# Causal attention with its openings overlapped, and one maximum over two heads where the keys are at most 512

### What does this kernel compute?

```python
xn = _layernorm(x, ln_gamma, ln_beta)
q = proj(Wq) / math.sqrt(DH)
k = proj(Wk)
v = proj(Wv)
scores = jnp.einsum('bhid,bhjd->bhij', q, k)
dist = jnp.clip(i[:, None] - i[None, :], 0, MAX_REL)
scores = scores + rel[:, dist][None]
scores = jnp.where(causal[None, None], scores, -jnp.inf)
attn = jax.nn.softmax(scores, axis=-1)
y = jnp.einsum('bhij,bhjd->bhid', attn, v)
```

### Which lines change?

The split and the value product move into the attention's phase, and the split goes in two pieces: the first 512 tokens, whose parts are stored and loaded for the first quad at once, and the other 1536, which follow. The stacks are no longer cleared; the products use only the 72 or 75 rows that hold data. The bias tables of the first attention are computed by GpSimd in the expert phase of the mixture ahead of it, and those of the first two quads are loaded there. An event over at most 512 keys covers two heads, which gives 336 events, of which 44 run before the first step of scan B.

```diff
-def operands(nc, wv, xn, qk, drams, v):
...
-def near_tables(nc, c, io):
...
+class NearTables:
...
+    def program(self, block, loaded, step, stored, near_loaded):
+        @block.sync
+        def _(sp):
+            sp.dma_start(rel[:], io["rel"]).then_inc(loaded, 16)
+            sp.wait_ge(step, 9)
+            sp.dma_start(io["s_ext"].rearrange("a h k n -> h a k n"), parts[:]).then_inc(stored, 16)
+            sp.wait_ge(stored, 16)
+            for q in range(2):
+                near_loads(sp, io["s_ext"], self.near_a, self.near_b, q, near_loaded)
+            sp.wait_ge(near_loaded, 48 * 16)
+        @block.gpsimd
+        def _(pool):
...
-M_ROW = 96
+M_ROW = 9 * DH
...
+def block_width(i, s):
+    return min(P * (i + 1), (s + 1) * 2 * GW) - s * 2 * GW
...
-            blocks = [("block", q, g, h, i, s) for i in range(4 * g, 4 * g + 4) for h in range(4)
-                      for s in range(1 + (i >= 8))]
+            blocks = []
+            for i in range(4 * g, 4 * g + 4):
+                for s in range(1 + (i >= 8)):
+                    heads = 2 if block_width(i, s) <= GW else 1
+                    blocks += [("block", q, g, h, heads, i, s) for h in range(0, 4, heads)]
...
+        pieces = (slice(0, GW), slice(GW, T))
...
-                sp.wait_ge(q_cleared, 1)
-                load(0)
+                for a in range(2):
+                    sp.dma_start(ks[M_ROW:M_ROW + 3, a].rearrange("p h t -> p (h t)"),
+                                 io["c_ones"]).then_inc(ones_in, 16)
+                store_parts(0)
+                sp.wait_ge(stored, 6 * 16)
+                load_q(sp, 0, pieces[0], first_loaded)
+                store_parts(1)
+                sp.wait_ge(stored, 12 * 16)
+                load_q(sp, 0, pieces[1], loaded_even)
+                load_k(sp, 0, pieces[1], loaded_even)
...
-                pe.wait_ge(k_cleared, 2)
+                for t in range(NT):
+                    m = pe.matmul(v_ps(t // 4)[:, t % 4 * P:(t % 4 + 1) * P], xn[:, t * P:(t + 1) * P], wv[:],
+                                  start=True, stop=True)
...
+                round_off(0, 0)
+                round_off(0, 1)
+                round_rest(0, 0)
+                round_rest(0, 1)
+                round_off(1, 0)
+                round_off(1, 1)
+                act.wait_ge(stored, 6 * 16)
+                load_k(act, 0, pieces[0], first_loaded)
+                act.wait_ge(v_ones, 1)
+                for g in range(NG):
+                    store_v(g)
+                round_rest(1, 0)
+                round_rest(1, 1)
...
-                    dve.tensor_reduce(mx[:, h, i, s:s + 1], a_ps[:, u % 2, 0:width], AX.X,
+                    scores = a_ps[:, u % 2, :].rearrange("p (h n) -> p h n", h=heads)
+                    dve.tensor_reduce(mx[:, h:h + heads, i, s], scores[:, :, 0:width], AX.X,
...
                 for u in range(EVENTS_FIRST):
+                    if u == 6:
+                        last_part(1, 0)
+                        last_part(1, 1)
                     event(u)
```

More of the change, by code:

```diff
@@ L437, in _, with experts @@
                     dve.tensor_tensor(x[:, group(g)], x[:, group(g)], tmp[:], ALU.add).then_inc(summed, 2)
-def experts(nc, c, w, xn, x):
+def experts(nc, c, w, xn, x, beside=None):
     with ExitStack() as ctx:
@@ L526, in experts @@
             yp = ctx3.enter_context(on_chip(nc.psum_tensor, "moe_y", [P, 2, GW], F32))
-            with phase(nc, "up_ready", "silu_done", "gated", "h_ready", "down", "summed") as (
-                    block, up_ready, silu_done, gated, h_ready, down, summed):
+            with phase(nc, "up_ready", "silu_done", "gated", "h_ready", "down", "summed", "nt_loaded", "nt_step",
+                       "nt_stored", "near_loaded") as (
+                    block, up_ready, silu_done, gated, h_ready, down, summed, nt_loaded, nt_step, nt_stored,
+                    near_loaded):
+                if beside is not None:
+                    beside.program(block, nt_loaded, nt_step, nt_stored, near_loaded)
                 @block.tensor
@@ L694, with near_loads, __init__, then @@
-M_ROW = 96
+def near_loads(sp, e, near_a, near_b, q, loaded):
+    for h in range(4):
+        for part in range(3):
+            for k, dst in ((1, near_a), (0, near_b)):
+                row = e[part, 4 * q + h, k, 0:2 * P]
+                skew = bass.AP(row.tensor, row.offset, [[1, P], [1, 2 * P]])
+                sp.dma_start(dst[:, q % 2, h, part, :], skew).then_inc(loaded, 16)
+class NearTables:
+    def __init__(self, nc, ctx, io, near_a, near_b):
+        self.io, self.near_a, self.near_b = io, near_a, near_b
+        n = 3 * P
+        self.rel = ctx.enter_context(on_chip(nc.sbuf_tensor, "nt_rel", [H, 2, P + 1], F32))
+        self.ext = ctx.enter_context(on_chip(nc.sbuf_tensor, "nt_ext", [H, 2, n], F32))
+        self.rest = ctx.enter_context(on_chip(nc.sbuf_tensor, "nt_rest", [H, 2, n], F32))
+        self.parts = ctx.enter_context(on_chip(nc.sbuf_tensor, "nt_parts", [H, 3, 2, n], BF16))
+    def program(self, block, loaded, step, stored, near_loaded):
+        n = 3 * P
+        io, rel, ext, rest, parts = self.io, self.rel, self.ext, self.rest, self.parts
+        @block.sync
[9 more added lines that the diff above has]
+        def _(pool):
+            k = 0
+            def then(ins):
+                nonlocal k
+                k += 1
+                ins.then_inc(step, 1)
+                pool.wait_ge(step, k)
+            then(pool.memset(ext[:], 0.0))
+            then(pool.memset(ext[:, 0, 0:P - 1], NEG))
+            then(pool.memset(ext[:, 1, 2 * P:n], NEG))
+            pool.wait_ge(loaded, 16)
+            then(pool.tensor_scalar(ext[:, 0, P - 1:2 * P], rel[:, 0, :], rel[:, 0, P:P + 1], None, ALU.subtract))
+            then(pool.tensor_scalar(ext[:, 1, P - 1:2 * P], rel[:, 1, :], rel[:, 0, P:P + 1], None, ALU.subtract))
+            then(pool.tensor_copy(parts[:, 0], ext[:]))
+            then(pool.tensor_tensor(rest[:], ext[:], parts[:, 0], ALU.subtract))
+            then(pool.tensor_copy(parts[:, 1], rest[:]))
+            then(pool.tensor_tensor(parts[:, 2], rest[:], parts[:, 1], ALU.subtract))
@@ L735, with causal_attention @@
 EVENTS_FIRST = EVENTS_BY[0]
-def causal_attention(nc, c, io, v, ot, near):
+def causal_attention(nc, c, io, wv, xn, qk, rest, v, ot, pt, near):
     n_near = 3 if near else 1
@@ L747, in causal_attention @@
         ks = sb("ca_k", [P, 2, 4, T], BF16)
-        pt = sb("ca_p", [P, 3, 4, GW])
+        parts = sb("ca_parts", [P, 2, 3, T], BF16)
         mx = sb("ca_mx", [P, 4, NT, 2])
         negm = sb("ca_negm", [P, 4, 4])
-        rest = sb("ca_rest", [P, 4, 4])
+        m_rest = sb("ca_m_rest", [P, 4, 4])
         mp = sb("ca_mp", [P, 3, 4, 4], BF16)
@@ L754, in causal_attention @@
         if near:
-            near_a = sb("ca_near_a", [P, 2, 4, 3, 2 * P], BF16)
-            near_b = sb("ca_near_b", [P, 2, 4, 3, 2 * P], BF16)
+            near_a, near_b = near
         a_ps = ctx.enter_context(on_chip(nc.psum_tensor, "ca_a", [P, 2, 2 * GW], F32))
@@ L759, in causal_attention @@
         o_ps = ctx.enter_context(on_chip(nc.psum_tensor, "ca_o", [P, GW], F32))
-        loads = 18 + 1 + (24 if near else 0)
-        with phase(nc, "q_cleared", "k_cleared", "loaded_even", "loaded_odd", "event_ready", "event_done", "combined",
+        loads = 18 + (24 if near else 0)
+        pieces = (slice(0, GW), slice(GW, T))
+        with phase(nc, "ones_in", "v_ones", "rounded", "left", "stored", "v_projected", "v_stored",
+                   "first_loaded", "loaded_even", "loaded_odd", "event_ready", "event_done", "combined",
                    "m_placed_even", "m_placed_odd", "b_scored", "b_exp", "b_out",
                    "o_stored", "mstep", "mx_cleared") as (
-                block, q_cleared, k_cleared, loaded_even, loaded_odd, event_ready, event_done, combined, m_placed_even, m_placed_odd, b_scored, b_exp, b_out, o_stored, mstep, mx_cleared):
+                block, ones_in, v_ones, rounded, left, stored, v_projected, v_stored, first_loaded,
+                loaded_even, loaded_odd, event_ready, event_done, combined, m_placed_even, m_placed_odd, b_scored, b_exp, b_out, o_stored, mstep, mx_cleared):
             loaded = (loaded_even, loaded_odd)
@@ L767, in causal_attention, with v_ps, loaded_all, load_parts @@
             nb = 4 * len(STEPS_B)
-            def clear(eng, b, a):
-                return eng.memset(b[:, a].rearrange("p h t -> p (h t)").bitcast(F32), 0.0)
-            def load_parts(eng, q, dst, src, of):
+            def v_ps(g):
+                return s_ps[:, g, :] if g < 3 else o_ps[:]
+            def loaded_all(q):
+                return 16 * (18 if q < 2 else 18 + loads)
+            def load_parts(eng, q, dst, src, of, cols, sem):
                 for a in range(3):
@@ L776, in load_parts @@
                         r = (3 * a + b) * DH
[L777 to L781, removed]
```

(164 more changed lines are left out.)

9 lines of the change are left out of this document (2 added, 7 removed).

### What does the profiler show before the change?

How to read it: one execution, slowest core, us unless ns; L and a number is a source line. 1 busy time by engine, 2 the same in 40 slices (tenths; PEclk the granted TensorE clock), 3 DMA queues, 4 the chain that set the end, 5 groups by cost and what they waited for, 6 DMA issues and landing times. The chain is left out here.

```text
span 6086.6 us, 183144 instructions
## 1 busy us (share of the span) xinstructions
PE 5421.1 (89%) x75696; PEld 3109.7 (51%) x75696; DVE 4368.6 (72%) x6366; ACT 3654.9 (60%) x6882; POOL 2441.3 (40%) x1788
## 2 busy tenths in 40 slices
PE   8766999757998999999999995889799999999998
PEld 5423444322333666666666662333366666666665
DVE  4346656247774888888888885777488888888886
ACT  1221555332665777777777771456577777777776
POOL 3000000010001766666666661000376666667664
PEclk8888999887999999999999997899899999999999
DMA  0003110011011333333333221120133333232332
GB/s 13 11 27 49 28 28 2 8 34 24 17 17 44 79 83 79 85 79 80 86 74 92 74 66 56 17 26 8 59 86 78 84 79 91 70 90 73 86 76 57
DMA packets 216425, 336.96 MB, mean 55 GB/s; under 512 B 48628, under 2 KB 92532, under 8 KB 214548
## 3 DMA queue, kind: packets, MB, share of 16 engines
q1 hardware_dynamic: 203008, 294.03, 20.8%
q10 hardware_dynamic: 12600, 31.33, 2.1%
HBM read 81.25 MB, written 10.56 MB: 15 GB/s over the span
## 5 line engine op out<-in xcount | busy, mean ns | idle before, releaser
L939 ACT ACTIVATE ca_p<-ca_s 128x512 f32<-128x512 f32 (+3 forms) x1920 | 911.9, 533 | 925.0 <-PE ca_s L843 602.3
L962 DVE TENSOR_REDUCE ca_mx<-ca_a 128x1 f32<-128x1024 f32 (+7 forms) x1152 | 1013.4, 910 | 486.1 <-PE ca_a L843 296.6
L1736 POOL TENSOR_TENSOR ll_tm<-ll_raw,ll_tab 128x512 f32<-128x512 f32 x768 | 1113.7, 1460 | 598.6 <-ACT ll_raw L1416 594.0
L1724 POOL TENSOR_TENSOR ll_rp<-ll_rp,ll_tm 128x512 f32<-128x512 f32 x768 | 1043.4, 1359 | 439.7 <-DVE ll_rp L1584 407.0
L1183 PE MATMUL ll_proj<-l_qkv,ll_xs 128*128 128x512 f32 x2304 | 1177.0, 608 | 18.3 <-DMA ll_xs<-l_xa 16.2
L1584 DVE TENSOR_TENSOR ll_rp<-ll_raw,ll_tab 128x512 f32<-128x512 f32 x768 | 822.2, 1071 | 0.1
L867 PE MATMUL ca_a<-ca_k,ca_q 128*128 128x512 bf16 (+3 forms) x1920 | 576.5, 369 | 213.0 <-DMA ca_q<-c_zero 82.1
L1615 DVE TENSOR_TENSOR ll_rp<-ll_rp,ll_rn 128x512 f32<-128x512 f32 x768 | 600.0, 821 | 65.8 <-ACT ll_rn L1485 64.3
L899 PE MATMUL ca_s<-ca_q,ca_k 128*128 128x512 bf16 (+3 forms) x1920 | 577.9, 353 | 42.8 <-DMA ca_q<-ca_mt 31.7
L1594 DVE TENSOR_REDUCE ll_ss<-ll_sq 128x8 f32<-128x512 f32 x768 | 519.4, 676 | 9.9 <-ACT ll_sq L1407 9.9
L1183 PEld LDWEIGHTS ll_proj<-l_qkv,ll_xs 128*128 128x128 f32 x2304 | 379.1, 191 | 274.0 <-issue 182.6
(11 more groups left out here) (230 smaller groups left out, 8578.5 us busy)
## 6 DMA issues: line engine op xcount, KB each, us to landing
ll_vw<-ll_vn SPq DMA_DIRECT2D x1152, 132.0 KB
ll_vw<-ll_vn SPq DMA_DIRECT2D x768, 66.0 KB
l_qkv<-l_qkv ACTq DMA_DIRECT2D x30, 512.0 KB
ca_q<-s_q SPq DMA_DIRECT2D x108, 128.0 KB
ll_xs<-l_xa SPq DMA_DIRECT2D x384, 32.0 KB, 2.0
lf_xs<-l_xb SPq DMA_DIRECT2D x96, 128.0 KB
ca_k<-s_k SPq DMA_DIRECT2D x81, 128.0 KB
l_wo<-l_wo ACTq DMA_DIRECT2D x10, 512.0 KB
```

The source lines that it names most:

```text
L939: act.activation(pt[:, s % 3, h, off:GW], s_ps[:, k % 3, off:GW], ACT.Exp).then_inc(b_exp, 1)
L962: dve.tensor_reduce(mx[:, h, i, s:s + 1], a_ps[:, u % 2, 0:width], AX.X, ALU.max).then_inc(event_done, 1)
L1724: pool.tensor_tensor(rp[:, par, i, :], rp[:, par, i, :], tm[:, i % 2, :], ALU.add).then_inc(rotated, 1)
L1736: pool.tensor_tensor(t, r, w.to_broadcast([P, 8, 2, LD // 2]), ALU.mult).then_inc(scaled_sin, 1)
```

### How fast was the old version?

| | |
|---|---|
| median of 3 (lowest to highest) | 6074.93 us (6067.15 to 6086.91) |
| profiled execution: its time, its span | 6088.4 us, 6086.6 us |
| TensorE, VectorE, ScalarE, GpSimd busy, share of the span | 89%, 72%, 60%, 40% |
| first attention: first rounding, first maximum, first exponential | 422.2, 485.2, 557.8 us |
| second attention: first rounding, first maximum | 1334.3, 1384.1 us |
| L962, maxima of scan A | 1152 instructions, 1013.4 us busy, 910 ns each |
| first mixture, expert phase: first gate product to last weighted sum | 297 to about 375 us |

### Faster or slower?

About level: a run takes 0.46% less time than it did.

| | before | after |
|---|---|---|
| median of 13 runs each, measured together | 6081.37 us | 6052.45 us (6030.14 to 6074.6) |
| ratio, 95% interval | | 0.9954 (0.9941 to 0.9967) |
| span of the profiled execution | 6086.6 us | 6048.9 us |
| first rounding to first exponential, three attentions | 135.6, 122.8, 118.1 | 103.7, 97.5, 91.0 |
| first to last exponential (scan B) | 562.1, 457.8, 469.6 | 581.4, 481.6, 475.9 |

The openings gave 84.3 us, of 93 that were forecast; scan B took 49.4 us of them back. The difference, 34.9 us, is nearly all of the 37.7 us between the two spans.

The account below looks back on a forecast made before the run. Attention between openings was taken as bound by TensorE, each opening as a chain paced by VectorE; 31 + 19 + 19 = 69 us net from openings plus 6 from paired maxima, 75 off 6075, gave 6000 us, range 5955 to 6045.

Parts of the forecast that it names:

- What bounds: Attention between its openings: bound by TensorE, 190.6 of 200 us busy at full clock, VectorE only 153.
- The openings: Start of each attention: scan B starts 39 us earlier in the first attention, 27 us earlier in each other.
- The first maximum: In an attention's opening: comes some 16 us after the first rounding instead of 63.
- the load's end: In the opening, load for the other 1536 tokens: ends near 50 us after the first rounding, by estimate.
- The maxima left before scan B: End of the opening: 36 events left, about 46 us, so scan B starts near 96 us.
- The moved work: From opening into TensorE's full stretch: about 14 wide blocks of scan A, some 8 us each attention.
- The paired maximum: VectorE's maxima: each pair saves 148 ns, 64 times per attention; counted as 2 us per attention.
- The tables in the mixture: Expert phase of the mixture: tables should fit beside 78 us of expert work; nothing charged.
- The way to the other side: Late second load, cold TensorE, table loads outlasting experts: 25 us lost per opening, 25 in mixture; about 6100 us; slower 0.05.

### Why was the prediction wrong in size?

The prediction was 6000 us (5955 to 6045) from a sum of 75 us off; measured were 6052 us and 29 us off. The direction was right.

**What bounds.** Scan B, from the first to the last exponential of an attention, was taken to be bound by TensorE at full clock, so that the maxima moved into it would cost only their own time: the sum allowed it 18 us more in the three attentions together (24 for moved work, less 6 for paired maxima). This is the step that failed. Scan B grew by 49.4 us, because TensorE runs more of it at 1.2 GHz, the lower of its two clocks: the granted clock there was 0.99, 0.99 and 0.98 of full speed in the three attentions before, and 0.97, 0.94 and 0.95 after; TensorE was busy 71.3 us more there and idle 21.9 us less. Two things meet. TensorE stands until VectorE has copied a finished output group out of the accumulator, up to 2.72 us with the new list of maxima (1.25 us before), and the clock falls behind such a wait; and its products over 72 and 75 rows, where the kernel before had 128, bring the clock back slowly. With the copy put ahead of the maxima, and nothing else changed, scan B was 68.3 us shorter and the kernel took 5977.99 us, ratio 0.9832 to the kernel before. With the products over all 128 rows, and the waits of 2.8 us left in place, scan B was 57.2 us shorter and the kernel took 5989.81 us, ratio 0.9871. Either ingredient taken away gives back 50 to 75 us; both together were not tried.

How much of this is due to the new list alone stays open. With the old list in the changed kernel the waits for the copy are at most 1.24 us and scan B has the products of the kernel before, yet it was 29.0 us longer than there (in single traces, 13 and 7 us above the medians of their kernels). The clock fell behind other waits: over the 16 us from the end of a wait of 6.44 us for the rows of maxima it was 0.55, where the kernel before had 0.82 behind 7.29 us. In the kernel before, the copy put first gave 0.9968, some 20 us; products over 72 rows in the first scan and 99 in the second left its second scan B at 451.2 us and full clock, but 75 rows were not tried there.

With the copy first in both kernels the sum would have been nearly right: the change then takes 98.4 us off the openings (forecast 93), adds 7.0 us to scan B (forecast 18) and is worth some 83 us by the ratios (forecast 75).

**The openings.** An opening is the time from the first rounding of an attention to its first exponential. Forecast were 39 + 27 + 27 = 93 us less; measured 31.9 + 25.3 + 27.1 = 84.3. The first maximum came 17 us after the first rounding (forecast 16). The first maximum behind the second load, that of the last 1536 tokens, came 59.6 and 57.5 us after it in the first two attentions and 51 us in the third (the load's end was forecast near 50): the last stores ahead of that load wait for VectorE to make the third parts after six events, and they were issued 25 us (first attention) after the first rounding; 18 transfers behind them needed some 30 us. The maxima left before scan B took 44, 40 and 40 us (forecast 46). That this came close is in part luck: 36 of them at 1.22 us, stretched by 72/58.8 for the gaps, would be 54 us, but some are narrower and the gaps were smaller (VectorE busy 36.24 of 40.00 us in the second attention).

**The moved work.** Forecast were 8 us per attention for about 14 wide blocks. By the two lists 13 maxima move into scan B, seven of them over 1024 keys, and one turn. TensorE's busy time in scan B with the copy first is 6.8, 9.7 and 14.6 us above that of before, in single traces. These differences hold changes of the clock too (0.96 in the third attention, 0.98 before), so they bear the forecast out only in size; the moved work alone was not measured.

**The paired maximum.** The forecast of 148 ns saved was right (1218 ns against 2 x 684), and so was that VectorE's busy time is not the limit. What it missed is that VectorE's order is: an engine with a third of its time idle (busy 319.27 of 481.60 us in the second scan B) still held the one instruction that TensorE needed.

**The tables in the mixture.** They cost nothing, as forecast: the first rounding of the first attention begins at 422.4 us, before at 422.2.

**The way to the other side.** The prediction's rival named a TensorE gone cold behind the second load. It was cold there (granted 0.50 for the 40 us of events in the second attention, 34.46 us of them busy), at no cost against the forecast; the clock was lost later, in scan B.

**Clock and waits.** With the copy first and the same products, TensorE is busy 40.1 us less in the three scans B, which is the clock, and idle 28.2 us less, which is the waits. Against before it is then busy 31.1 us more, the moved work and what is left of the lower clock, and idle 50.1 us less. Part of this the kernel before could have had too: the same copy order shortened its scan B by 25.9 us.

### What carries over to other kernels?

A change that regroups the work of an engine off the critical path also moves the one instruction in its queue that the critical engine waits for: list what stands ahead of that instruction at each boundary before and after, not only the busy time. Price a stretch bound by TensorE with the clock that its waits and products leave it, and look for short waits that come back. Put the copy that frees an accumulator ahead of work that nobody waits for yet; here that was worth 74 us in the changed kernel, where the whole change gave 29. A test of one ingredient in the other kernel shows something only at the same size: 99 rows do not stand for 75.

### What did the runs show of the hardware?

TensorE's granted clock went with the rows of its products as well as with its waits. In the kernel before, over the 72 events ahead of the second scan B, products over 72 rows instead of 128 turned 0.63 into 0.50, its lower level of 1.2 GHz. In the changed kernel, between the second load and scan B of the second attention, products over 72 rows had 0.50 throughout, with TensorE busy 34.46 of 40.00 us; the same products over 128 rows, the added ones without data, had 0.72, busy 27.29 of 38.20 us. The busy share is itself larger at the lower clock, so the two shares are no measure of the work; but behind the waits of 7.29 and 6.44 us for the rows of maxima TensorE was busy 15.63 and 15.77 of 16.00 us, and had 0.82 in the kernel before and 0.55 with the short rows.

The Trainium skill, "TensorE: Matmul & The Clock Gate", section "Part 1: The HAM clock gate", says that the clock is set by how busy the engine has been recently; the trace agrees that a standing engine loses its clock (from 1.00 to 0.50 behind a wait of 2.72 us), and shows that here the rows of a product made a difference as well. What exactly is counted, these runs do not show.
